# Weighting one batch's values ahead of turning the next batch's probabilities

**Profiler page.** The page is one execution under the profiler, slowest core; times in us unless marked ns, Lnnn a source line. Parts: engine busy times, 40 slices in busy tenths (PEclk is TensorE's granted clock), DMA queues, the critical chain, the costliest instruction groups (busy, mean ns, idle before and its releaser), DMA issues.

```text
span 1777.0 us, 74614 instructions
## 1 busy us (share of the span) xinstructions
PE 1687.9 (95%) x28028; PEld 1510.7 (85%) x28028; DVE 1257.8 (71%) x4239; ACT 1009.3 (57%) x3486; POOL 1201.1 (68%) x1163
## 2 busy tenths in 40 slices
PE   5999999999999999999999983999999999999997
PEld 5888888888888888888888862999999999999996
DVE  4577767777777777777767656777777777777775
ACT  3655555555555555555555543556666666655554
POOL 2577777777777677777777762566666666666665
PEclk9999999999999999999999985999999999999999
DMA  4654344343434434334343334677777777777775
GB/s 123 180 181 143 102 116 121 107 120 101 116 107 122 116 102 116 108 107 134 101 115 108 99 91 150 161 172 170 171 172 174 174 172 173 171 171 170 170 171 92
DMA packets 177678, 243.03 MB, mean 137 GB/s; under 512 B 25580, under 2 KB 142588, under 8 KB 177004
## 3 DMA queue, kind: packets, MB, share of 16 engines
q1 hardware_dynamic: 136140, 182.89, 34.7%
q0 software_dynamic: 41184, 55.37, 18.3%
HBM read 156.34 MB, written 86.29 MB: 137 GB/s over the span
## 4 chain that ended last, share of the span: by engine, by line
PE 73%; POOL 10%; issue 9%; DVE 5%; DMA 1%; SPq 1%; ACT 0%; DVEq 0%; POOLq 0%; ACTq 0%
PE pf_h L775 18%; PE pf_y L802 16%; PE ps_s L643 8%; PE ps_qk L595 6%; PE ps_o L671 5%; PE ps_t L654 4%; POOL q_bd L1308 4%; PE ps_vy L748 3%; PE ps_vy L708 3%; POOL s_sb L1289 3%; PE ps_qk L602 3%; PE pf_x L788 3%; PE ps_vy L732 2%; PE ps_s L630 2%; DVE x_sb L887 1%
## 5 line engine op out<-in xcount | busy, mean ns | idle before, releaser
L1364 POOL DMA_INDIRECT out<-f_y,f_id x210 | 364.0, 1733 | 240.6 <-ACT f_y L1266 202.4
L1289 POOL TENSOR_TENSOR s_sb<-s_sb,rs 128x360 f32<-128x360 f32 x336 | 220.7, 657 | 225.4 <-DVE rs L1017 222.9
L1164 ACT ACTIVATE s_sb<-ps_s,mx 128x120 f32<-128x120 f32 x784 | 275.7, 362 | 87.6 <-DVE mx L1005 87.6
L1325 POOL DMA_INDIRECT slots<-xn,pos x224 | 220.0, 982 | 58.1 <-issue 53.6
L775 PE MATMUL pf_h<-f_xh,f_wh 128*128 128x256 f32 x840 | 248.6, 296 | 3.9 <-DVE f_wl L1095 2.1
L643 PE MATMUL ps_s<-k_pad,q_bd 128*64 128x70 f32 (+2 forms) x5152 | 245.6, 236 | 0.0
L802 PE MATMUL pf_y<-w_hi,f_hh 128*128 x840 | 243.4, 290 | 1.6 <-DVE f_t L1132 1.6
L1266 ACT ACTIVATE f_y<-f_t,f_cw 128x256 f32<-128x256 f32 x210 | 95.7, 502 | 259.8 <-DVE f_t L1132 259.7
L1095 DVE TENSOR_TENSOR f_wl<-f_w,f_wh 128x1024 fp32r<-128x1024 f32 x105 | 128.6, 1225 | 161.8 <-ACT f_wh L1235 161.8
L775 PE MATMUL pf_h<-f_xl,f_wh 128*128 128x256 f32 x840 | 239.3, 285 | 0.0
L775 PE MATMUL pf_h<-f_xh,f_wl 128*128 128x256 f32 x840 | 239.2, 285 | 0.0
(11 more groups left out here) (138 smaller groups left out, 4541.6 us busy)
## 6 DMA issues: line engine op xcount, KB each, us to landing
f_w<-in_W SPq DMA_DIRECT2D x105, 512.0 KB, 4.5
f_x<-slots SPq DMA_DIRECT2D x105, 272.0 KB, 2.8
v_win<-v_pad SPq DMA_DIRECT2D x488, 40.0 KB
v_win<-v_pad SPq DMA_DIRECT2D x244, 60.0 KB
x_in<-in_x SPq DMA_DIRECT2D x56, 224.0 KB, 3.4
v_pad<-v_sb SPq DMA_DIRECT2D x224, 56.0 KB
x_res<-in_x SPq DMA_DIRECT2D x56, 224.0 KB, 2.8
out<-x_sb SPq DMA_DIRECT2D x56, 224.0 KB, 3.2
```

Source lines behind the costliest of these rows:

```text
L1164: mm = act.activation(s_sb[:, kb, t, :], ps_s[kb % 2][:, t], ACT.Exp, bias=mx[:, kb, t:t + 1], accum_out=sm[:, kb, t:t + 1])
L1289: pool.tensor_tensor(s_sb[:, kb, 0:n, :], s_sb[:, kb, 0:n, :], rs[:, kb, 0:n].unsqueeze(2).broadcast_to([P, n, KK]), ALU.mult).then_inc(pr ...
L1325: pool.indirect_dma_start(slots, bass.IndirectOffsetOnAxis(ap=pos[0:HT, o.parity, 2 * h + i:2 * h + i + 1], axis=0), xn2[0:HT, o.parity, h ...
L1364: pool.indirect_dma_start(out, bass.IndirectOffsetOnAxis(ap=f_id[:, i.slot(4), h, :], axis=0), f_y[:, i.slot(4), h, :], None, compute_op=A ...
```

**Old kernel.**

| | us |
|---|---|
| median of 3 runs | 1780.89 (1779.15 to 1785.94) |
| the profiled execution | 1778.89 |
| its span | 1777.0 |
| TensorE matmul, busy | 1687.9 (95%) |
| TensorE weight load, busy | 1510.7 (85%) |
| VectorE, busy | 1257.8 (71%) |
| GpSimd, busy | 1201.1 (68%) |
| ScalarE, busy | 1009.3 (57%) |

**Reference program.**

```python
q = x @ wq.T + bq; k = x @ wk.T + bk; v = x @ wv.T + bv      # x: layer-normed
logits = einsum('ndhw,ndkhw->nkhw', q, unfold7x7(k)) * scale
attn = softmax(logits, axis=1)
out = einsum('nkhw,ndkhw->ndhw', attn, unfold7x7(v))         # then @ wo.T + bo
x = x + out
t = x + sum over the top 2 experts of weight * (gelu(ln(x) @ W1 + b1) @ W2 + b2)
```

**Patch.** In each step TensorE issues the weighting of batch k-4 ahead of the transposes of batch k-3; before, the transposes came first. The waits move with their work, and no other engine's program changes.

```diff
-                    b, kb = lag(j, k, 3)
-                    if b.inside:
-                        for count in due(probabilities_made, b.lin(BATS, kb + 1)):
-                            pe.wait_ge(probabilities_made, count)
-                        for count in due(turned_probabilities_kept, b.lin(BATS, kb - 1)):
-                            pe.wait_ge(turned_probabilities_kept, count)
-                        for u in range(UNITS[kb // G]):
-                            mm = pe.transpose(ps_t[kb % 2][0:KK, u, :], s_sb[:, kb, u, :], id_sb[:, :])
-                        mm.then_inc(probabilities_turned, 1)
-
                     b, kb = lag(j, k, 4)
                     if b.inside:
                         for count in due(turned_probabilities_kept, b.lin(BATS, kb + 1)):
...
                         mm.then_inc(values_weighted, 1)
+                    b, kb = lag(j, k, 3)
+                    if b.inside:
+                        for count in due(probabilities_made, b.lin(BATS, kb + 1)):
+                            pe.wait_ge(probabilities_made, count)
+                        for count in due(turned_probabilities_kept, b.lin(BATS, kb - 1)):
+                            pe.wait_ge(turned_probabilities_kept, count)
+                        for u in range(UNITS[kb // G]):
+                            mm = pe.transpose(ps_t[kb % 2][0:KK, u, :], s_sb[:, kb, u, :], id_sb[:, :])
+                        mm.then_inc(probabilities_turned, 1)
+
                     if k == 1 and n.inside:
```

**Predicted.** Attention bound by TensorE and an equally long loop through ScalarE, VectorE and GpSimd; 8 to 15 us lost over 56 bands, less some 3 us, gave about +10: 1791 us, 8 times in 10 between 1768 and 1806.

**Effect.** Run time went up by 0.63%.

The kernel with the change took 1788.93 us in the median of 10 runs (1785.33 to 1794.9), the kernel before 1778.45 us in the median of 10 (1775.22 to 1785.94). The ratio is 1.0063, with a 95% interval of 1.0046 to 1.0079: the change makes the kernel slower, by some 8 to 14 us.

A forecast was written before the change was run, and what follows sets the result against it.

The forecast's parts named there:

- The main cause: Step 1 of a band: the weighting waits for VectorE's low part; transposes that filled 0.35 us of that wait come afterwards.
- TensorE's time saved in steps 2 to 5: Attention bands: mostly given back as a longer wait before the next band's turn, where TensorE already stood 8.1 us over 48 bands.
- the forecast's rival: Second loop has more slack; six steps save 0.14 us each, 30 us in all, 1751 us; faster by over 0.5%: 0.18.
- The switch of kind of matmul: Transposes to narrow weighting makes the weight load stand; with transposes last, a step may save some 0.14 us.
- the loss to the wait: About 24 of 48 bands lose 0.25 to 0.37 us, the others perhaps 0.1 to 0.2; 8 to 15 us over 56.
- the 3 us that it took off: Some 3 us gained from steps 2 to 5 in bands where TensorE, not the other loop, came last.

**Why the prediction was right, and where a step missed.**

The forecast was 1791 us, slower by about 10; the kernel took 1788.93 us, slower by 10.5.

The main cause, as forecast: in step 1 of each band TensorE can't weight values before VectorE has made the low part of an earlier batch, and in every band between 100 and 960 us it starts 0.11 to 0.12 us after that, whichever order is used. Before, two transposes ran inside that wait; now they stand behind it and ahead of the q projection. From the weighting's weight load to the q projection's it took 0.40 us before and takes 0.57 us now in nearly every band: the loss is the place of the two transposes. With the new order in step 1 alone the kernel took 1786.17 us against 1780.61 us, with it in the five other steps 1784.19 us, a ratio whose interval holds 1. Between the ranks matmuls (which follow the q projection) of the first and the last band the profiles show 991.6 us before, 999.9 with the change, 999.6 with step 1 alone and 992.6 with the other five. With the low part made early, so that the wait is gone, the kernel with the new order took 1760.86 us and that with the old one 1767.67 us: without the wait the new order is the faster.

The forecast also had TensorE's time saved in steps 2 to 5 given back as a longer wait at the turn of the normed tokens that opens the next band. That held too. TensorE's idle time ahead of the turn grew from 0.33 to 0.93 us a band, and from the ranks to the turn, over GpSimd and VectorE, it took 12.70 us in both kernels. With all steps but step 1 in the new order that idle time was 0.91 us, and turn to ranks was not longer. So the forecast's rival, in which the savings of all six steps count and the time falls to 1751 us, had no room.

The switch of kind of matmul was sized about right. The forecast had 0.14 us saved a step by loading full-width weights after the transposes. By the medians of the gaps between weight loads it was scores to transposes 0.08, transposes to weighting 0.17 and weighting to the next work 0.03 us before, and with the new order and the low part early scores to weighting 0.08, weighting to transposes 0.03 and transposes to the next work -0.03 us: 0.28 against 0.08, 0.20 us a step. Not every step kept all of it: from its scores to the next step's, step 0 became shorter by 0.11 us with the change and step 3 by 0.15 us. The Trainium skill states, in TensorEngine Tiling (Array Packing), Key Properties, that a change of tiling mode drains TensorE. The trace is consistent with that on the way from full-width transposes to the 32-wide weighting (0.17 us) and shows little of it the other way (0.03 us).

Two terms of the sum missed, in opposite directions. The first is the loss to the wait. The forecast read the idle column, where the weighting waited 24 times in 48 bands, as half the bands waiting, and put 0.25 to 0.37 us on those and 0.1 to 0.2 us on the others; over 56 bands these terms add up to 9.8 to 16 us, not to the 8 to 15 that it gave. In fact the low part came last in every band between 100 and 960 us, and the loss was 0.145 us in the mean, 8.1 us. The column counts idle time after the modelled ends of the transposes, so a wait that they cover does not show in it. The second is the 3 us that it took off for bands in which TensorE came last at the turn. There were none: in both kernels the turn loaded at most 0.06 us after VectorE's last normalisation in every one of these bands, so there was nothing to gain. The sum by what the bands show is +8 and not +10, so it is partly luck that the forecast came within 0.5 us of the measured change. The rest of the 10.5 us was not found in the bands. In the profiles, the kernel with the change is 4.7 us later at the first ranks, with a granted clock of 0.73 of full speed from 20 to 45 us against 0.93; but the old order with the low part early shows 0.73 and as late a start, so that this is not shown to belong to the change.

**What to carry to other kernels.**

Before two pieces of work on an in-order engine change places, ask which of them waits. Work that waits for nothing belongs ahead of the wait, where it costs nothing. The wait itself is best shortened at its source, here by one operation of VectorE moved up (1780.61 to 1760.86 us with the new order, 1767.67 with the old). An engine that starts 0.05 us after its input in every round is bound by a loop through other engines, however busy it is: what it saves on work outside that loop comes back as idle time there, and a busy share that falls (95 to 92%) is no gain.

**What was not expected of the hardware.**

The gaps between TensorE's weight loads differed with the kinds of matmul and with their order: 0.17 us from the transposes (120 columns) to the weighting (32 columns), 0.08 us from the scores (64 columns) to either, 0.03 us from the weighting to full-width work, and none between full-width loads, where the next load began 0.03 us ahead of the last one's end. So the order of three groups changed their gaps from 0.28 to 0.08 us a step with no change of the work. Why the gap is long one way and short the other is not shown.
